# A graph-attention layer: another order of GpSimd, ACT and VectorE, with mask and maximum ahead of the chunks in odd slots

## The edit

The work is the same. In odd slots VectorE now does the mask and the row maximum of graph g before the three chunks (before: chunk 0, mask, chunk 1, maximum, chunk 2), and ACT does the exponentials of graph g, behind the high half of graph g-1, before chunk 2 (before: at the end of the slot, behind the values). GpSimd prepares the normalisation factors before it splits h. The rest reorders the start: when weight matrices are measured, scaled and split, when the bias of the output is made, and in which PSUM column and at what point TensorE sums the peak of the fourth matrix.

```diff
--- before.py
+++ after.py
@@ -124,7 +124,7 @@
         first_turned = [ps_scores[1][:, 1, 0:C * S], ps_proj[1][:, 0:C * S]]
         last_turned = ps_scores[0][:, :, :].bitcast(F16)
         late_turned = [ps_scores[1][:, j, 0:C * S] for j in range(2)]
-        peak_sum = [ps_scores[0][:, 0, 0:1], ps_scores[0][:, 1, 0:1], ps_scores[1][:, 0, 0:1], ps_scores[0][:, 1, 0:1]]
+        peak_sum = [ps_scores[0][:, 0, 0:1], ps_scores[0][:, 1, 0:1], ps_scores[1][:, 0, 0:1], ps_ctx[:, 0:1]]
         scores = [ps[:, :, 0:C * S] for ps in ps_scores]
         ctx_sum = ps_ctx[:, 0:HEADS * V1].rearrange("p (h d) -> p h d", h=HEADS)
 
@@ -424,10 +424,10 @@
             def slot(g):
                 if has(g - TURN_BEHIND):
                     split_context(g - TURN_BEHIND)
+                if has(g + STATS_AHEAD):
+                    norm_factors(g + STATS_AHEAD)
                 if has(g + NORM_AHEAD):
                     split_h(g + NORM_AHEAD)
-                if has(g + STATS_AHEAD):
-                    norm_factors(g + STATS_AHEAD)
                 if has(g + MASK_AHEAD):
                     widen_mask(g + MASK_AHEAD)
                 if has(g + BIAS_AHEAD):
@@ -438,10 +438,9 @@
             pool.wait_ge(s_b_raw, 1)
             nc.gpsimd.tensor_copy(bv_wide[:, :, :], b_raw[:, 2, :].unsqueeze(2).broadcast_to([P, C, P])).then_inc(
                 s_bv_wide, 1)
-            for j in range(2, 4):
-                norm_factors(j)
-                if j == 2:
-                    split_h(j)
+            norm_factors(2)
+            split_h(2)
+            norm_factors(3)
             for g in range(-PROJ_AHEAD, LAST + 1):
                 slot(g)
 
@@ -516,11 +515,14 @@
                 if has(g + NORM_AHEAD):
                     normalise_x(g + NORM_AHEAD)
                 chunk(k, 1)
-                chunk(k, 2)
                 if g % 2 == 1 and has(g - SPLIT_BEHIND):
                     high_half(g - SPLIT_BEHIND)
+                    exponentials(g)
+                chunk(k, 2)
                 v_high(k)
-                if has(g):
+                if g == 0:
+                    matrix_hi(3)
+                if has(g) and g % 2 == 0:
                     exponentials(g)
 
             act.wait_ge(s_b_turn, 1)
@@ -529,22 +531,20 @@
             normalise_x(0)
             normalise_x(1)
             first_high(0)
+            matrix_hi(0)
             first_high(1)
-            matrix_hi(0)
+            normalise_x(2)
             matrix_hi(2)
-            normalise_x(2)
             for c in range(C):
                 chunk(0, c)
+            matrix_hi(1)
             normalise_x(3)
-            matrix_hi(1)
             v_high(0)
             v_high(1)
             for c in range(C):
                 chunk(1, c)
             normalise_x(4)
-            slot(0)
-            matrix_hi(3)
-            for g in range(1, LAST + 1):
+            for g in range(LAST + 1):
                 slot(g)
 
             high_half(B - 3)
@@ -687,17 +687,19 @@
                     chunk(k, 0)
                     chunk(k, 1)
                     chunk(k, 2)
+                    if g == 0:
+                        scales(3, 3)
+                        nc.vector.scalar_tensor_tensor(out_scale, pow2[:, 2:3], 1.0 / H_UP, pow2[:, 3:4],
+                                                       ALU.mult, ALU.mult).then_inc(s_consts, 1)
                     if has(g):
                         mask_scores(g)
                         row_max(g)
                 else:
-                    chunk(k, 0)
                     if has(g):
                         mask_scores(g)
-                    chunk(k, 1)
-                    if has(g):
                         row_max(g)
-                    chunk(k, 2)
+                    for c in range(C):
+                        chunk(k, c)
                     if has(g - SPLIT_BEHIND):
                         low_half(g - SPLIT_BEHIND)
                 v_low(k)
@@ -715,8 +717,8 @@
             moments(2)
             scales(0, 0)
             first_low(0)
+            matrix_peak(2)
             first_low(1)
-            matrix_peak(2)
             up_bias(0)
             matrix_lo(0)
             scales(2, 1)
@@ -732,20 +734,17 @@
             v_low(0)
             moments(4)
             v_low(1)
-            matrix_peak(3)
+            dve.wait_ge(s_bvwf, 1)
+            dve.wait_ge(s_bf, 16)
+            nc.vector.tensor_tensor(out_bias[:, :], ps_ctx[:, 0:H], bf_rows[:, :], ALU.add).then_inc(s_out_bias, 1)
             chunk(1, 0)
             chunk(1, 1)
             nc.vector.scalar_tensor_tensor(score_scale, pow2[:, 0:1], 1.0 / (H_UP * H_UP * D ** 0.5), pow2[:, 1:2],
                                            ALU.mult, ALU.mult).then_inc(s_consts, 1)
-            dve.wait_ge(s_bvwf, 1)
-            dve.wait_ge(s_bf, 16)
-            nc.vector.tensor_tensor(out_bias[:, :], ps_ctx[:, 0:H], bf_rows[:, :], ALU.add).then_inc(s_out_bias, 1)
             chunk(1, 2)
             moments(5)
+            matrix_peak(3)
             dve.wait_ge(s_consts, 1)
-            scales(3, 3)
-            nc.vector.scalar_tensor_tensor(out_scale, pow2[:, 2:3], 1.0 / H_UP, pow2[:, 3:4],
-                                           ALU.mult, ALU.mult).then_inc(s_consts, 1)
             for g in range(3):
                 slot(g)
             matrix_lo(3)
@@ -902,7 +901,7 @@
                 else:
                     landed(pe, s_p_turned[ring], mix // 2)
                 if mix == 0:
-                    pe.wait_ge(s_out_bias, 1)
+                    pe.wait_ge(s_w_scale[3], 1)
                 done(pe, s_v_lo, mix)
                 done(pe, s_context, mix - 1)
                 vi = mix % V_RING
@@ -937,7 +936,8 @@
                     done(pe, s_chunk_lo[1], k - 1)
                 chunk(k, 2)
                 if g == 0:
-                    pe.wait_ge(s_w_scale[3], 1)
+                    pe.wait_ge(s_out_bias, 1)
+                    sum_peak(3)
                 if has(g) and g % 2 == 0:
                     done(pe, s_chunk_lo[2], g + 1)
                     done(pe, s_p_lo, g - 1)
@@ -985,7 +985,6 @@
             done(pe, s_chunk_lo[1], 0)
             chunk(1, 1)
             chunk(1, 2)
-            sum_peak(3)
             for g in range(LAST + 1):
                 slot(g)
```

## What the kernel has to compute

```python
h = relu(layernorm(x))                       # x: 128 graphs x 128 tokens x 384, float32
q, k, v = h @ Wq + bq, h @ Wk + bk, h @ Wv + bv          # 384x384 weights, 6 heads of 64
scores = einsum('bhqd,bhkd->bhqk', q, k) / sqrt(64)
probs = softmax(scores + where(adj, 0, -9e15), axis=-1)
ctx = einsum('bhqk,bhkd->bhqd', probs, v)
out = x + ctx @ Wf + bf
```

## Baseline

| what | before |
| --- | --- |
| median of 3 runs | 936.63 us (936.62 to 936.9) |
| the profiled execution: its time, its span | 935.52 us, 933.7 us |
| TensorE matmul (PE), busy | 915.4 us (98%) |
| VectorE (DVE), busy | 836.5 us (90%) |
| GpSimd (POOL), busy | 677.1 us (73%) |
| ACT, busy | 632.5 us (68%) |
| granted TensorE clock in all slices | 0.9 of full speed or more |

### Profiler output for the unedited kernel

The page is one execution under the profiler, slowest core; times in us unless marked ns, Lnnn a source line. Parts: engine busy times, 40 slices in busy tenths (PEclk is TensorE's granted clock), DMA queues, the critical chain, the costliest instruction groups (busy, mean ns, idle before and its releaser), DMA issues.

```text
span 933.7 us, 27850 instructions
## 1 busy us (share of the span) xinstructions
PE 915.4 (98%) x10439; PEld 702.6 (75%) x10439; DVE 836.5 (90%) x1570; ACT 632.5 (68%) x1549; POOL 677.1 (73%) x1157
## 2 busy tenths in 40 slices
PE   7799999999999999999999999999999999999997
PEld 6577777777777777777777777777777777777774
DVE  6799998998998998998998998998998998998987
ACT  4676676676676676676676676676676676776763
POOL 4687777777777777777777777777777777777741
PEclk9999999999999999999999999999999999999999
DMA  6389989999899889889979899899988989889876
GB/s 192 67 148 175 168 167 180 165 171 185 166 166 184 165 168 186 167 163 189 164 164 191 159 167 191 165 160 178 171 168 177 179 161 195 159 165 184 150 115 161
DMA packets 454888, 156.31 MB, mean 167 GB/s; under 512 B 420313, under 2 KB 454754, under 8 KB 454754
## 3 DMA queue, kind: packets, MB, share of 16 engines
q1 hardware_dynamic: 454736, 154.53, 87.3%
q10 hardware_dynamic: 18, 0.00, 0.0%
HBM read 29.82 MB, written 25.17 MB: 59 GB/s over the span
## 4 chain that ended last, share of the span: by engine, by line
PE 92%; DVE 4%; issue 1%; POOL 1%; ACT 1%; DMA 1%; SPq 0%; ACTq 0%; POOLq 0%; DVEq 0%
PE ps_proj L251 77%; PE ps_scores L878 7%; PE ps_ctx L913 2%; PE ps_ctx L911 2%; PE ps_ctx L915 2%; DVE p_half L645 1%; DMA w_raw<-in_L_gnn_Wq_dram 0%; DVE masked L633 0%; DVE qk_lo L619 0%; DVE peak L586 0%; DVE w_lo L579 0%; ACT ps_scores L496 0%; DMA c_turned<-h_half 0%; DVE v_lo L626 0%; POOL h_half L388 0%
## 5 line engine op out<-in xcount | busy, mean ns | idle before, releaser
L251 PE MATMUL ps_proj<-h_turned,w_hi 128*128 128x256 f16 x2298 | 383.5, 273 | 5.2 <-DVE qk_lo L619 2.5
L251 PE MATMUL ps_proj<-h_turned,w_lo 128*128 128x256 f16 x1149 | 313.2, 273 | 0.0
L481 ACT ACTIVATE qk_hi<-ps_proj,b_up 128x256 f16<-128x256 f32 x383 | 181.5, 475 | 112.5 <-PE ps_proj L251 112.5
L251 PEld LDWEIGHTS ps_proj<-h_turned,w_hi 128*128 128x128 f16 x2298 | 215.7, 98 | 31.0 <-issue 2.7
L496 ACT ACTIVATE ps_scores<-masked,neg_max 128x128 f32<-128x128 f32 x762 | 231.8, 361 | 2.9 <-DVE neg_max L639 2.9
L619 DVE SCALAR_TENSOR_TENSOR qk_lo<-ps_proj,b_up,qk_hi 128x256 f16<-128x256 f32 x383 | 177.8, 479 | 29.2 <-ACT qk_hi L481 27.8
L251 PE MATMUL ps_proj<-w_hi,c_turned 128*128 128x384 f16 x768 | 187.3, 326 | 0.2 <-DMA c_turned<-h_half 0.2
L251 PE MATMUL ps_proj<-w_hi,h_turned 128*128 128x384 f16 x756 | 185.1, 327 | 2.1 <-DVE qk_lo L619 2.1
L376 POOL CAST c_half<-context 128x384 f16<-128x384 f32 x124 | 63.4, 512 | 148.7 <-DVE context L663 148.6
L488 ACT ACTIVATE v_hi<-ps_proj 128x384 f16<-128x384 f32 x126 | 62.4, 495 | 156.0 <-PE ps_proj L251 155.9
L421 POOL TENSOR_TENSOR resid<-x_in,out_bias 128x384 f32<-128x384 f32 x128 | 127.8, 999 | 11.4 <-DVE out_bias L742 1.2
(11 more groups left out here) (98 smaller groups left out, 1617.1 us busy)
## 6 DMA issues: line engine op xcount, KB each, us to landing
x_in<-in_x_dram SPq DMA_DIRECT2D x63, 384.0 KB, 3.9
out_dram<-y_out SPq DMA_DIRECT2D x63, 384.0 KB, 3.2
adj_in<-in_adj_dram SPq DMA_DIRECT2D x64, 32.0 KB, 3.0
p_turned<-p_half SPq DMA_TRANSPOSE x127, 4.5
h_turned<-h_half SPq DMA_TRANSPOSE x126, 3.4
c_turned<-c_half SPq DMA_TRANSPOSE x124, 3.0
w_raw<-in_L_gnn_Wq_dram SPq DMA_DIRECT2D x1, 576.0 KB, 4.4
w_raw<-in_L_gnn_Wv_dram SPq DMA_DIRECT2D x1, 576.0 KB, 6.0
```

The lines of the kernel that those rows point to most:

```text
L251: last = nc.tensor.matmul(o, w, m, start=start and i == 0, stop=stop and i == len(pairs) - 1)
L481: nc.scalar.activation(qk_hi[:, (k // 2) % 2, a, c, :], chunk_bank(k, c)[:, 0:PAIR], ACT.Identity, bias=b_up[:, a, c:c + 1]).then_inc(s_ch ...
```

## A guess before measuring

The prediction took TensorE to set the steady-state time, with the values' wait in odd slots landing on it: 936.6 + 75 - 2 gives 1009 us, range 990 to 1026 us, chance of slower 0.95.

## Measured

The kernel now needs 8.1% more time.

| what | before | after |
| --- | --- | --- |
| median | 936.75 us (936.62 to 936.9, 4 runs) | 1012.08 us (1011.1 to 1013.15, 4 runs) |
| ratio to before, 95% interval | | 1.0806 (1.0792 to 1.0819) |
| span of the profiled execution | 933.7 us | 1009.3 us |
| first and last row of the output's addition (y_out) begin at | 75.0 and 930.7 us | 81.2 and 1006.3 us |
| one pair of slots, from one row maximum to that of the second slot behind it | 317.50 - 303.45 = 14.05 us | 322.07 - 306.89 = 15.18 us |

The changed kernel is 75 us slower. Of that, 6.2 us are there at the first output. Nearly all of the rest comes evenly, 1.13 us in every pair of slots (over twelve pairs the changed kernel takes (489.19 - 306.89) / 12 = 15.19 us each). The last 2.5 us come near the end, between the output rows that begin at 903.71 and 918.53 us before, and at 976.77 and 994.12 us after.

The account below looks back on a forecast made before the run.

Parts of the forecast that it names:

- TensorE sets the time in the steady state: Between 100 and 400 us TensorE was busy 300.00 of 300 us, so a wait there lengthens the kernel.
- VectorE cannot run ahead to make up: In odd slots VectorE ends with the normalisation, which waits for the mixing matmuls that end TensorE's slot.
- The size, 1.2 us for 63 pairs, 75 us: In odd slots the values wait about 1.2 us for chunk 0's split, behind mask and maximum: 63 x 1.2 = 75 us.
- the exponentials ahead of the last chunk fit in: ACT's last chunk waits for exponentials (1.82 us); VectorE enters the even slot about half a microsecond later, just ahead of the scores.
- the start, put at 2 us gained: Reorderings of the start, where TensorE has idle time, gain a few microseconds at most; 2 us was a guess.

## Afterwards

### Why the prediction was right, and which term of it was not

The main cause is shown: in odd slots TensorE's matmuls for the values (v) reuse the PSUM bank of chunk 0, the first of the slot's three k projections, and wait until VectorE has split that chunk, that is, has written its low half. With mask and maximum ahead of it, the split ends 2.40 us behind the moments (VectorE's mean and variance of a later graph, the operation ahead of all three) in place of 0.48 us. 1.92 us more, less the 0.78 us that the split had to spare, makes 1.14 us; a pair of slots took 15.18 us in place of 14.05 us, 1.13 us more. The changed kernel took 1012.08 us against 936.75; with VectorE's order alone in the kernel of before it took 1004.58 us, with the same 0.94 us of idle TensorE ahead of the values; with the orders of VectorE and ACT put back and all else of the change left in, 936.13 us; with the mask alone ahead of chunk 0, 944.94 us.

- That TensorE sets the time in the steady state and has no slack to hide a wait: right. It was busy for 300.00 of 300 us before, and for 281.28 after.
- That VectorE cannot run ahead to make up, because it ends each slot with a normalisation that waits for TensorE's last matmuls: right that it cannot. Its moments in the odd slot began 0.90 us (492.65 - 491.75) behind TensorE's first chunk matmul of that slot, 0.91 us (399.28 - 398.37) before, and the delay came whole in each pair. The row that waits, though, is the one ahead of the normalisation: the addition of the output (L655) sat idle 0.37 us for TensorE's output projection. The normalisation behind it then starts at 491.95 us without idle time, just after the last mixing matmul ends (491.72 + 0.19 = 491.91 us), so the two ties are worth nearly the same.
- The size, 1.2 us for 63 pairs, 75 us: measured 1.13 us, so 63 x 1.13 = 71 us. The forecast let the operations follow each other without overlap; the trace has them 0.03 us closer, and rounding up did the rest.
- That the exponentials ahead of the last chunk fit in: right for the steady state of the changed kernel. VectorE began the even slot's moments 1.31 us (485.40 - 484.09) behind TensorE's first chunk matmul of that slot, 0.90 us (391.64 - 390.74) before: 0.41 us later, where about half a microsecond was forecast, and the scores did not wait. But the forecast treated the ACT order as harmless, and it is so only in this company: alone in the kernel before it made 1059.05 us of 936.72, since the exponentials then wait for a later maximum and hold back chunk 2's split, and with it the next slot.
- The term that failed is the start, put at 2 us gained. With the orders of VectorE and ACT put back, the new start gave 0.6 us in the median (936.13 against 936.72): 1.7 us in the five executions whose mean granted clock was 1.000 (median 935.01 us), 0.2 us in the five at 0.998 (median 936.5 us). So the guess was nearly right where the clock held, and what it left out are longer waits and a lower clock. Together with the odd slots' orders, what is left beside the 71 us is 75.3 - 71.2 = 4.1 us lost, not 2 won. The output rows put it at both ends of the kernel: the first output came 6.2 us later, of which the first three pairs explain 3 x 1.13 = 3.4 us, and another 2.5 us came near the end. At three places there, two in the start and one near the end, each behind a TensorE wait of 2.1 to 2.7 us, the windows show a lower granted clock. By an estimate from these windows (0.23 x 2.5 + 0.45 x 2.5 us in the first) each fall withheld about 1.7 us of TensorE's work at full clock, 5.1 us in all, as much as the whole loss. The two misses, 4 us too much in the steady state and 6 us too little in the start and the end, partly cancel: that the forecast of 1009 us came so near 1012.08 is in part luck. No run had all three waits at an unchanged clock, so how much of the 6 us is the clock and how much the waits is not shown.
- One thing stays open. The changed kernel takes 7.5 us more than the kernel of before with VectorE's order alone (1012.08 against 1004.58 us), though a pair of slots takes as long in both (15.18 and 15.17 us), and in the trace of the latter the clock held in the start. No run joined VectorE's order with ACT's order alone or with the new start alone, so which of the two brings this on is not shown.

The Trainium skill, in Perfetto Trace Analysis, Optimization Strategy, says that the same gap repeating on the engine that should be saturated can mean that there isn't enough SBUF or PSUM for the next tile. The trace agrees: 53 gaps of 0.94 us between 100 and 900 us, each a wait for one of three rotating PSUM banks. Here a later release of the bank brought them on; whether one more bank would take them away was not tried.

### What to carry to other kernels

Ahead of moving work forward on a helper engine, look up which of its results frees a buffer for the bottleneck engine, and how much room that result has; work up to the room is free (0.78 us here), and all beyond it is paid in every iteration. Where the helper's iteration begins with something that the bottleneck finishes last, it cannot get ahead to pay it back. Two reorderings that are made to go together are to be timed alone as well: here each was dear by itself (VectorE's +67.9 us, ACT's +122.3 us), and the whole change, with both in it, cost 75.3 us.

### What the runs showed of the hardware that was not expected

Full busy time of TensorE hides a loss. With the mask alone ahead, the trace has it busy for 300.00 of 300 us and names no wait between 100 and 900 us, just as before, and yet a pair took 14.18 us in place of 14.05 us and the kernel 8.2 us more. Pipelined matmuls overlap in the rows (a row of 0.27 us is followed by the next 0.11 us later), so a wait shorter than the overlap leaves no gap; the distance between starts shows it (0.23 us in place of 0.11 us ahead of the values). The count of matmuls shows it too: 5717 between 400 and 900 us against 5767 before, 0.9% fewer, as a pair takes 0.9% longer. The Trainium skill says in Perfetto Trace Analysis, Identifying the Most-Contended Engine, that matmul busy time is no good measure of how close TensorE is to its peak; this pair of kernels agrees.

The granted clock fell in the start of the changed kernel, and once near its end. Windows there (for each the length, then the busy us of PE, PEld, DVE, ACT and POOL with the number of instructions, the clock, the DMA share, GB/s):

```profile
42.50:45.00 2.50, 2.08 (x14) 1.46 (x15) 2.47 (x6) 1.68 (x4) 0.18 (x1) 0.77 0.07 14
45.00:47.50 2.50, 2.50 (x15) 1.79 (x13) 1.45 (x3) 0.63 (x2) 2.20 (x5) 0.55 1.13 211
...
57.50:60.00 2.50, 2.50 (x25) 1.76 (x24) 1.52 (x3) 1.98 (x5) 1.66 (x3) 0.50 0.00 0
60.00:65.00 5.00, 5.00 (x67) 3.98 (x66) 4.38 (x10) 2.09 (x5) 3.50 (x7) 0.91 0.71 132
...
985.00:990.00 5.00, 4.75 (x59) 3.09 (x61) 4.54 (x8) 1.83 (x6) 0.40 (x1) 0.66 0.43 82
```

TensorE had waited 2.2 us until 42.86 us, 2.7 us until 56.64 us and 2.1 us until 985.25 us. From 57.5 to 60 us it ran at 0.50, the lower of its two levels (1.2 of 2.4 GHz), all the time. The length of the wait does not settle it: in the same kernel a wait of 2.5 us until 28.75 us was followed by 1.00 in the windows up to 40 us. The kernel with VectorE's order alone also waited 2.7 us, until 55.76 us, and kept 1.00 in the windows from 40 to 50 and from 50 to 60 us; it had no wait of 2.2 us ahead of it. What decides was not tried.
